# The gammas' broadcast load of an attention kernel, issued behind the mask's first read

## The chip, the cores and the metric

The kernel runs on the 8 NeuronCores of one Trainium2 chip, every core with the same program and an eighth of the batch. The cores don't talk to each other. A core has the engines TensorE (PE), VectorE (DVE), ScalarE (ACT), GpSimd (POOL) and SyncE (SP), each with its own instruction stream, and 16 DMA engines. The metric is the device time in microseconds of the slowest core; less is better.

## The reference

Two blocks run one after the other on `x` and `ctx_1024`, both 64 x 128 x 256 in float32 (batch, positions, features). The first has three transformer layers with 8 heads: layer 0 over the context, layer 1 over `x`, and layer 2 with the queries and keys of layer 1's result and the values of layer 0's. The second is a cross attention with 16 heads. What matters here is the attention of the first block:

```python
scores = einsum('bhqd,bhkd->bhqk', q, k) / sqrt(dk)
sc = softmax(where(dam, scores, NEG)) * src_mask * dam
distcum, disttot = cumsum(sc, -1), sum(sc, -1, keepdims=True)
dist = sqrt(clip((disttot - distcum) * abs(j - i), 0, None))
gamma = -softplus(gammas)            # one number per layer and head
te = clip(exp(dist * gamma), 1e-5, 1e5)
scores = softmax(where(dam & src_mask, scores * te, NEG))
```

`dam` is a Toeplitz mask per layer and head: one row of bits, decided by `alphas` and `gumbel_E`, shifted by one place from query to query. `gammas` are 3 x 8 numbers.

## The kernel before

A core has 8 batch entries in 4 groups of 2. The work is cut into steps (projections, scores, maxima, exponentials and so on) for each group and layer, and each engine works off a list of steps written out by hand (`TENSOR_PLAN`, `SCALAR_PLAN`, `VECTOR_PLAN`, `POOL_PLAN`, `SYNC_PLAN`). Engines meet through semaphores alone. Ahead of its list every engine runs a setup of its own, in program order, and this case lies in that setup.

SP's setup (L750 on) is the function `setup`. It issues the load of `dam` (L752) and of the first group's `ctx_f` (through `load`, L738), then the gammas' load (L755). This is one row of 48 float32 numbers, read 128 times, so that each partition has a copy: 24 KB. Then SP waits until VectorE has decided the mask's rows (`dam_ready`), writes them to DRAM (L758, 12 KB), waits until that write has landed (`dam_out`), and reads them back as overlapping windows, one shift per partition (`bring_dam`, L700). The windows of layer 0 come in two halves: `bring_dam(sp, 0, 0)` on SP's queue and `bring_dam(act, 0, 1)` on ACT's, 96 KB each, on one semaphore (`toeplitz_in[0]`). Behind it SP issues the first `x_f` (L738), the padding mask (L762), weights (L692), the windows of layers 1 and 2, and later the norms' rows and the FFN weights. Before the FFN weights of layer 2 it waits for POOL (`biases_zeroed`) and for VectorE's `fold` (`rows_ready`).

VectorE's setup (L1166 to L1213) decides the mask's rows (L1173 to L1176), scales the bias of the keys (L1179), and then waits for the gammas (L1181). Behind this wait, in program order: the sign and the positive part of the gammas (L1182 to L1184), the positions, head masks, later keys and the chain of the cumulative sum (L1188 to L1209), and the end of the gammas' work (L1212, L1213). Then its list begins, with the eviction of the first keys `k_f` (L634), the first maximum (L1224), and the first distance, which is the first to use the finished gammas (L1236).

ACT's setup waits for `gamma_ready` (L1073), for the softplus (L1074, L1076); its list of exponentials comes behind. POOL's setup waits for `gamma_ready` (L1380) before it clears the row biases (L1381) and the padding bias (L1382).

TensorE's list begins with the first keys' projection, seven warm-up matmuls without a result (L1005), and the first scores: four matmuls that put the mask's windows into PSUM (L859; they wait for `toeplitz_in[0]`), then the products of `k_f` with itself (L873; they wait for VectorE's eviction). L915 is the first matmul of the first attention product of group 0, some 32 us later.

Of the kernel before, what the change touches and what calls it, by code (L numbers as in the profile page):

```python
# [33 lines left out]
P = 128  # L34
# [4 lines left out]
L, H, DFF = 3, 8, 1024  # L39
# [8 lines left out]
UH = 8  # L48
# [198 lines left out]
def steps_of(table):  # L247
    yield from table
# [142 lines left out]
def build(nc, t):  # L391
# [5 lines left out]
    with ExitStack() as ctx:  # L397
        def sb(name, shape, dt=F32):
            return ctx.enter_context(nc.sbuf_tensor(name, shape, dt))

        def sem(name):
            return ctx.enter_context(nc.semaphore(name))
# [25 lines left out]
        gam = sb("gam", [P, 2, L * 2 * UH])  # L428
# [30 lines left out]
                    for places in TOKEN_BUFFERS}  # L459
# [28 lines left out]
        dam_loaded, gammas_in, rows_in, pads_in, cols_in, pad_bias_in, norms_in = (  # L488
            sem(n) for n in ("dam_loaded", "gammas_in", "rows_in", "pads_in", "cols_in", "pad_bias_in",
                             "norms_in"))  # L490
# [65 lines left out]
        def read_out(eng, g, *steps):  # L556

            for i in range(GEN_BANKS):
                mine = [gen_order[i].upto(g, step) for step in steps if GEN_BANK[g, step] == i]
                if mine:  # L560
                    wait(eng, gen_free[i], max(mine))

        def take(eng, g, step):

            i = GEN_BANK[g, step]
            wait(eng, gen_full[i], gen_order[i].upto(g, step))
            return gen_ps[i], gen_free[i]
# [122 lines left out]
        def bring_small(eng, i):  # L690
            first, n = SMALL_W_LOADS[i]
            eng.dma_start(small_w[:, first:first + n], t["small_w"][:, first:first + n]).then_inc(small_w_in[i], 16)  # L692

        def bring_dam(eng, l, bank):

            h, rows_ = l * H + bank * H // 2, slice(bank * HALF, (bank + 1) * HALF)
            first, windows = h * 2 * S + S - HALF - (HALF - 1), dam_bias[l][rows_].rearrange("p i c s -> p (i c) s")
            if WINDOW[l] == SEG:
                src = bass.AP(dam_rows_dram.tensor, first, [[1, HALF], [2 * S, H // 2], [1, SEG]])
                eng.dma_start(windows, src).then_inc(toeplitz_in[l], 16)  # L700
                return
            for early in range(2):
                src = bass.AP(dam_rows_dram.tensor, first + early * HALF, [[1, HALF], [2 * S, H // 2], [1, S]])
                eng.dma_start(windows[:, :, early * S:(early + 1) * S], src).then_inc(toeplitz_in[l], 16)
# [16 lines left out]
        @block.sync  # L721
        def _(sp):
            def load(g, name):

                order, slots = load_order[name], LOAD_SLOTS[name]
                last = order.last(g, ("load", name), slots)
                if last is not None:
                    users = {"ctx_f": [("k", 0), ("v", 0), ("kx",), ("vx",)], "x_f": [("k", 1), ("v", 1)],
                             "ctx_t": [("o", 0)], "x_t": [("o", 1)], "pad_mask": [("kx",)]}[name]
                    if name in ("ctx_f", "x_f"):  # L730
                        for step in users:
                            take(sp, last[0], step)
                    else:
                        read_out(sp, last[0], *users)
                slot = LOAD_SLOT[g, name]
                dst = {"ctx_f": ctx_f, "x_f": x_f, "ctx_t": ctx_t, "x_t": x_t, "pad_mask": pad_mask}[name][:, slot]
                src = bass.AP(t["pad"].tensor, g * T, [[0, P], [1, T]]) if name == "pad_mask" else t[name][g]
                sp.dma_start(dst, src).then_inc(loaded[name][slot], 16)  # L738

            def store(g):  # L740
                sp.wait_ge(tok_done, tok_order.upto(g, ("tok", 3, 1)))
                sp.dma_start(t["out"][g], out_t[:, :, :]).then_inc(out_done, 16)

            def bring_ffn(l):
                sp.dma_start(up_w[l][:, :, :], t["up"][FFN_LAYERS.index(l)]).then_inc(up_w_in[l], 16)
                sp.dma_start(down_w[l][:, :, :], t["down"][FFN_LAYERS.index(l)]).then_inc(down_w_in[l], 16)

            steps = steps_of(SYNC)

            def setup():  # L750

                sp.dma_start(dam_in[:, :, :, :], t["dam"]).then_inc(dam_loaded, 16)  # L752
                early = [next(steps) for _ in range(EARLY_LOADS)]
                load(early[0][0], early[0][1][1])
                sp.dma_start(gam[:, 0, :], bass.AP(t["gammas"].tensor, 0, [[0, P], [1, L * 2 * UH]])).then_inc(gammas_in, 16)  # L755

                sp.wait_ge(dam_ready, 1)
                sp.dma_start(dam_rows_dram, dam_rows[:, :]).then_inc(dam_out, 16)  # L758
                sp.wait_ge(dam_out, 16)
                bring_dam(sp, 0, 0)  # L760
                load(early[1][0], early[1][1][1])
                sp.dma_start(pads[:, :], t["pad"]).then_inc(pads_in, 16)  # L762
                bring_small(sp, V_W)
                for bank in range(2):
                    bring_dam(sp, 1, bank)
                for g, step in early[2:4]:
                    load(g, step[1])
                bring_small(sp, X_W)
                bring_small(sp, O_W)
                sp.dma_start(rows[:, :], t["rows"]).then_inc(rows_in, 16)  # L770
                for bank in range(2):
                    bring_dam(sp, 2, bank)
                for g, step in early[4:]:
                    load(g, step[1])
                sp.dma_start(norms[:, :, :].rearrange("p n d -> p (n d)"),
                             bass.AP(t["norms"].tensor, 0, [[0, P], [1, 2 * NORMS * D]])).then_inc(norms_in, 16)
                bring_ffn(0)

                sp.wait_ge(biases_zeroed, 1)
                sp.wait_ge(rows_ready, 1)  # L780
                for i in range(3):
                    sp.dma_start(row_bias[i:i + 1, :, :], rows_parts[:, i, :]).then_inc(rows_out, 16)
                bring_small(sp, LATE_W)
                sp.wait_ge(pads_ready, 1)
                for i in range(3):
                    sp.dma_start(pad_parts_dram[i].rearrange("(b s) -> b s", b=B), pads_parts[:, i, :]
                                 ).then_inc(pads_out, 16)
                sp.wait_ge(pads_out, 16 * 3)
                for first in (0, HALF):
                    sp.dma_start(pad_bias[first:first + 3, :], pad_parts_dram).then_inc(pad_bias_in, 16)  # L790
                bring_ffn(2)

            setup()
            for g, step in steps:
                if step[0] == "load":
                    load(g, step[1])
                else:
                    store(g)
            sp.wait_ge(out_done, 16 * GROUPS)
# [700 lines left out]
```

## Time and profile before

| | us |
|---|---|
| median of 3 runs | 385.8 (385.61 to 385.84) |
| the profiled execution | 386.0 |
| its span, slowest core (core 1) | 384.3 |
| spans of the eight cores | 380.9 to 384.3 |
| TensorE, busy on core 1 | 364.1 |
| VectorE, busy on core 1 | 341.9 |
| ACT, busy on core 1 | 310.6 |

The span runs from a core's first instruction to its last. All times of rows are in us from that core's start. "Granted clock" is the mean share of TensorE's full clock that it was granted in a stretch.

### The profile page before, as it was taken

The page shows a single profiled execution, that of the slowest core. Times are in us where ns is not written, and L with a number is a line of the kernel's source. Part 1 is how long each engine was busy: PE and PEld are TensorE (multiplying, and loading weights), DVE is VectorE, ACT ScalarE, POOL GpSimd, SP SyncE. Part 2 cuts the span into 40 slices and gives each one's busy share as a digit, 9 for nine tenths or more (in the row PEclk, how much of TensorE's full clock was granted, in tenths as well). Part 3 has the DMA queues.
Part 4 walks back from the last instruction along what each step waited for, and adds up shares of the span by engine and source line. Part 5 has one row for each costly group of instructions (what it writes and reads, how often), then busy time and mean ns, then how long its engine had stood idle before and what let it go on. Part 6 is the DMA issues. An engine that isn't in the chain of part 4 may idle for free.

```text
span 384.3 us, 10051 instructions; the slowest of 8 cores (380.9 to 384.3 us)
## 1 busy us (share of the span) xinstructions
PE 364.1 (95%) x3544; PEld 276.8 (72%) x3544; DVE 341.9 (89%) x888; ACT 310.6 (81%) x1269; POOL 107.5 (28%) x236
## 2 busy tenths in 40 slices
PE   8599799999999999999999999999999999999992
PEld 4476476787778778866778788788778866787561
DVE  3789989999999999999999999899999888717883
ACT  4179989899999969889999999967878798274780
POOL 4003031323422061343211352330623242103421
PEclk9799989999999999999999999999999999999999
DMA  2899961040000100000000200000000000000001
GB/s 69 180 230 204 333 214 37 3 96 3 2 3 3 53 17 29 1 3 2 3 2 3 84 1 2 2 4 2 0 29 3 0 2 2 2 1 2 1 29 55
DMA packets 7756, 16.36 MB, mean 43 GB/s; under 512 B 3138, under 2 KB 3710, under 8 KB 6940
## 3 DMA queue, kind: packets, MB, share of 16 engines
q1 hardware_dynamic: 7004, 15.10, 13.8%
q10 hardware_dynamic: 704, 0.64, 0.8%
q8 instruction: 28, 0.46, 0.5%
q14 instruction: 20, 0.16, 0.1%
HBM read 14.66 MB, written 1.07 MB: 41 GB/s over the span
## 4 chain that ended last, share of the span: by engine, by line
PE 48%; DVE 37%; ACT 7%; issue 4%; DMA 1%; POOL 1%; SPq 0%; DVEq 0%; POOLq 0%; ACTq 0%
PE gen_ps L827 12%; DVE X L1246 7%; PE gen_ps L997 6%; PE gen_ps L947 5%; DVE E L1233 4%; PE gen_ps L835 4%; PE gen_ps L901 3%; PE scores_ps L883 3%; ACT X L1085 3%; DVE tok L1325 3%; DVE X L1259 3%; PE scores_ps L873 3%; DVE nm L1224 2%; DVE res L1298 2%; ACT E L1085 2%
## 5 line engine op out<-in xcount | busy, mean ns | idle before, releaser
L1085 ACT ACTIVATE X<-X,nm 128x128 f32<-128x128 f32 x192 | 69.2, 371 | 7.9 <-DVE nm L1268 7.7
L1085 ACT ACTIVATE E<-scores_ps,nm 128x128 f32<-128x128 f32 x192 | 67.3, 377 | 9.2 <-DVE nm L1224 9.0
L1398 POOL TENSOR_TENSOR X<-X,later_keys 128x256 f32<-128x256 f32 x48 | 35.3, 757 | 106.0 <-DVE X L1259 106.0
L827 PE MATMUL gen_ps<-f_buf,up_w 128*128 128x256 f32 x256 | 58.5, 382 | 0.2 <-DVE f_buf L622 0.2
L997 PE MATMUL gen_ps<-down_w,hidden 128*128 128x256 f32 x256 | 57.9, 380 | 0.0
L1224 DVE TENSOR_REDUCE nm<-scores_ps 128x8 f32<-128x1024 f32 x40 | 48.4, 1213 | 5.5 <-PE scores_ps L873 3.9
L827 PEld LDWEIGHTS gen_ps<-f_buf,up_w 128*128 128x128 f32 x256 | 47.4, 190 | 7.9 <-issue 1.1
L997 PEld LDWEIGHTS gen_ps<-down_w,hidden 128*128 128x128 f32 x256 | 47.7, 190 | 6.9 <-DVE hidden L652 0.2
L1246 DVE SCALAR_TENSOR_TENSOR X<-E,rz,pos_f 128x128 f32<-128x128 f32 x192 | 47.2, 315 | 0.7
L1085 ACT ACTIVATE XX<-scores_ps,nm 128x128 f32<-128x128 f32 x128 | 45.1, 393 | 3.1 <-DVE nm L1224 2.1
L1085 ACT ACTIVATION_READ_ACCUMULATOR E<-scores_ps,nm 128x1 f32 x192 | 41.7, 217 | 0.0
L1233 DVE TENSOR_TENSOR_SCAN E<-chain,E 128x768 f32<-128x768 bf16 x24 | 40.9, 1704 | 0.0
L1085 ACT ACTIVATION_READ_ACCUMULATOR X<-X,nm 128x1 f32 x192 | 37.8, 197 | 0.0
L1415 POOL TENSOR_SCALAR rz_wide<-rz 128x128 f32<-128x128 f32 x40 | 13.7, 356 | 68.0 <-DVE rz L1273 64.8
L1085 ACT ACTIVATION_READ_ACCUMULATOR XX<-scores_ps,nm 128x1 f32 x128 | 29.7, 232 | 0.0
L873 PE MATMUL scores_ps<-k_f 32*64 32x128 f32 x768 | 28.2, 286 | 0.7 <-DVE k_f L634 0.7
L1115 ACT ACTIVATE X<-X,root_floor 128x768 f32<-128x768 f32 x24 | 22.9, 954 | 5.6 <-DVE X L1246 5.4
L873 PEld LDWEIGHTS scores_ps<-k_f 32*64 32x64 f32 x768 | 22.1, 139 | 6.4 <-issue 5.4
L615 ACT COPY probs_f<-gen_ps 128x384 f32<-128x384 f32 (+1 forms) x41 | 21.1, 529 | 5.5 <-PE gen_ps L901 3.5
L947 PE MATMUL gen_ps<-small_w,att_f 128*128 128x256 f32 x96 | 24.6, 386 | 0.9 <-issue 0.7
L1259 DVE SCALAR_TENSOR_TENSOR X<-X,scores_ps 128x512 f32<-128x512 f32 (+1 forms) x48 | 24.2, 546 | 0.9 <-ACT X L1125 0.9
L615 DVE COPY probs_f<-gen_ps 128x384 f32<-128x384 f32 (+1 forms) x39 | 23.4, 605 | 0.8 <-PE gen_ps L901 0.3
(141 smaller groups left out, 759.4 us busy)
## 6 DMA issues: line engine op xcount, KB each, us to landing
up_w<-in_up SPq DMA_DIRECT2D x2, 1024.0 KB, 11.1
down_w<-in_down SPq DMA_DIRECT2D x2, 1024.0 KB, 13.2
small_w<-in_small_w SPq DMA_DIRECT2D x3, 512.0 KB, 10.6
norms<-in_norms SPq DMA_DIRECT2D x1, 1536.0 KB, 12.0
small_w<-in_small_w SPq DMA_DIRECT2D x1, 1280.0 KB, 8.1
ctx_f<-in_ctx_f SPq DMA_DIRECT2D x4, 256.0 KB, 3.4
x_f<-in_x_f SPq DMA_DIRECT2D x4, 256.0 KB, 3.5
ctx_t<-in_ctx_t SPq DMA_DIRECT2D x4, 256.0 KB, 5.7
```

Of the source, the lines that this page charges most:

```text
L615: last = copy(probs_f[:, P_SLOT[g, u], half * n:(half + 1) * n], ps[:, 0:n])
L827: mm = nc.tensor.matmul(ps[:, i * T:(i + 1) * T], w[:, k, c * P:(c + 1) * P], src[:, k, :], start=(k == 0), stop=(k == C - 1))
L873: mm = nc.tensor.matmul(out[halves[b], bank * BANK + at:bank * BANK + at + S], k[head, c, first:first + HALF], k[head, c, b * S:(b + 1) * ...
L947: nc.tensor.matmul(out, att[:, c, b, :], w[:, c, :], start=(c == 0), stop=False)
L997: nc.tensor.matmul(out, hidden[:, f, b * S:(b + 1) * S], down_w[l][:, f, :], start=(f == 0), stop=False)
L1085: a = nc.scalar.activation(dst[:, to:to + n], src[:, at:at + n], ACT.Exp, bias=minus_max[:, h:h + 1], accum_out=sums[:, h:h + 1])
L1115: nc.scalar.activation(x, x, ACT.Ln, bias=root_floor[:, :]).then_inc(ln_done, 1)
L1224: nc.vector.tensor_reduce(nm1[:, UNIT[g, u], :], unit_heads(scores_ps[SLOT[g, u]][:, :]), AX_X, ALU.max, negate=True).then_inc(max1_done, 1)
L1233: nc.vector.tensor_tensor_scan(e, chain[FIRST_KEY_MASK[l]][:, ::-1], e, 0.0, ALU.mult, ALU.add).then_inc(scan_done, 1)
L1246: ins = nc.vector.scalar_tensor_tensor(out=X[:, p, first:first + n], in0=E[:, E_SLOT[g, u], first + 1:first + n + 1], scalar=rz1[:, UNIT[g ...
L1259: ins = nc.vector.scalar_tensor_tensor(out=part, in0=part, scalar=1e-5, in1=scored[:, :, early, 0:HALF if early else S], op0=ALU.max, op1= ...
L1398: ins = nc.gpsimd.tensor_tensor(part, part, later, ALU.add)
```

## The change

One line of SP's `setup` moves: the gammas' load is issued behind `bring_dam(sp, 0, 0)` instead of ahead of the wait for `dam_ready`. Its size, its source and its semaphore stay as they are.

```diff
                 load(early[0][0], early[0][1][1])
-                sp.dma_start(gam[:, 0, :], bass.AP(t["gammas"].tensor, 0, [[0, P], [1, L * 2 * UH]])).then_inc(gammas_in, 16)
 
                 sp.wait_ge(dam_ready, 1)
                 sp.dma_start(dam_rows_dram, dam_rows[:, :]).then_inc(dam_out, 16)
                 sp.wait_ge(dam_out, 16)
                 bring_dam(sp, 0, 0)
+                sp.dma_start(gam[:, 0, :], bass.AP(t["gammas"].tensor, 0, [[0, P], [1, L * 2 * UH]])).then_inc(gammas_in, 16)
                 load(early[1][0], early[1][1][1])
```

## Rows read from the trace of the kernel before

**Rows 1.** The page's shares of the span on core 1: busy us, instructions.

```profile
PE 364.1 (95%) x3544; PEld 276.8 (72%) x3544; DVE 341.9 (89%) x888; ACT 310.6 (81%) x1269; POOL 107.5 (28%) x236
```

**Rows 2.** The cores: span and mean granted clock of each.

```profile
core 1: 384.3 us, clock 0.985
core 2: 380.9 us, clock 0.988
core 3: 383.5 us, clock 0.984
...
core 5: 382.7 us, clock 0.987
```

**Rows 3.** Chain of waits, core 1, first 20 us: start, length, what.

```profile
1.67 5.50 DMA gam<-in_gammas
...
13.15 0.89 DVE k_f L634 x2
14.04 0.04 issue
14.08 1.98 PE scores_ps L873 x32
```

**Rows 4.** Timeline of core 1, SP's issues: start, length, line, tiles.

```profile
1.67 0.42 SPq L755 DMA_DIRECT2D gam<-in_gammas  x1
4.83 0.32 SPq L758 DMA_DIRECT2D dam_rows<-hidden  x1
7.38 0.69 SPq L700 DMA_DIRECT2D dam_bias<-dam_rows  x1
8.11 0.74 SPq L738 DMA_DIRECT2D x_f<-in_x_f  x1
```

**Rows 5.** DMA issues, core 1, first 16 us: KB, us to landing.

```profile
x_f<-in_x_f SPq DMA_DIRECT2D x1, 256.0 KB, 7.1
...
dam_bias<-dam_rows ACTq DMA_DIRECT2D x1, 96.0 KB, 5.5
...
gam<-in_gammas SPq DMA_DIRECT2D x1, 24.0 KB, 5.5
```

**Rows 6.** DMA issues, core 1, of 6 to 8 us alone.

```profile
dam_bias<-dam_rows SPq DMA_DIRECT2D x1, 96.0 KB, 4.3
```

**Rows 7.** Timeline of core 1, VectorE and TensorE: idle time before in brackets.

```profile
7.20 0.19 DVE L1182 TENSOR_SCALAR hidden<-gam 128x48 f32<-128x48 f32 x1 [2.10 <-DMA gam<-in_gammas]
...
12.98 0.41 PE L859 MATMUL scores_ps<-dam_bias,turned_bf 64*64 64x512 bf16 x4 [4.09 <-DMA dam_bias<-dam_rows]
...
45.96 0.44 PE L915 MATMUL gen_ps<-ident,rz_wide 128*128 128x128 f32 x2 [1.58 <-ACT probs_f L615]
```

**Rows 8.** Timeline of core 2, VectorE, SP and TensorE.

```profile
5.30 0.19 DVE L1182 TENSOR_SCALAR hidden<-gam 128x48 f32<-128x48 f32 x1 [0.38 <-DMA gam<-in_gammas]
6.15 0.69 SPq L700 DMA_DIRECT2D dam_bias<-dam_rows  x1
12.17 1.22 PE L873 MATMUL scores_ps<-k_f 32*64 32x128 f32 x32 [1.54 <-DVE k_f L634]
...
44.12 0.44 PE L915 MATMUL gen_ps<-ident,rz_wide 128*128 128x128 f32 x2 [1.57 <-ACT probs_f L615]
```

**Rows 9.** Timeline of core 3, VectorE and TensorE.

```profile
6.36 0.19 DVE L1182 TENSOR_SCALAR hidden<-gam 128x48 f32<-128x48 f32 x1 [1.01 <-DMA gam<-in_gammas]
...
12.68 0.41 PE L859 MATMUL scores_ps<-dam_bias,turned_bf 64*64 64x512 bf16 x4 [2.62 <-DMA dam_bias<-dam_rows]
13.24 1.98 PE L873 MATMUL scores_ps<-k_f 32*64 32x128 f32 x32
...
46.71 0.44 PE L915 MATMUL gen_ps<-ident,rz_wide 128*128 128x128 f32 x2 [1.58 <-ACT probs_f L615]
```

**Rows 10.** Timeline of core 5, TensorE, the first scores.

```profile
14.00 1.72 PE L873 MATMUL scores_ps<-k_f 32*64 32x128 f32 x32 [0.63 <-DVE k_f L634]
```

**Rows 11.** Core 1 in stretches: stretch, length, busy us, clock, DMA share, GB/s.

```profile
10.00:30.00 20.00, 16.33 (x119) 12.73 (x120) 15.78 (x47) 10.68 (x42) 0.44 (x1) 0.83 0.91 199
```

**Rows 12.** Core 3 in the same stretch.

```profile
10.00:30.00 20.00, 17.24 (x116) 13.23 (x116) 14.34 (x41) 9.93 (x40) 0.00 (x0) 0.74 0.81 192
```

## The prediction

> **What bounds the kernel now.** I read the shares first: TensorE is busy for 95% of the span and VectorE for 89% [rows 1]. Every engine's order is written out by hand, so an engine that starts late has hardly any idle time to catch up in. Next the cores: the time is that of the slowest, core 1 with 384.3 us, against 380.9 on core 2 [rows 2]. All cores run the same program, so what differs between them is a free experiment. Last the chain of waits at the start of core 1 [rows 3]. It is carried by the gammas' load from 1.67 us to its landing 5.50 later, then by VectorE's setup up to the eviction of k_f at 13.15, then by the first scores at 14.08. VectorE sits idle for 2.10 us before its first use of the gammas at 7.20, and the load ended that idle time [rows 7]. The gammas are therefore already the last arrival of the start-up.
>
> **How a late gamma reaches the end.** From the first use of the gammas to the first scores it takes 14.08 - 7.20 = 6.88 us on core 1 [rows 3, 7], 12.17 - 5.30 = 6.87 on core 2 [rows 8] and 13.24 - 6.36 = 6.88 on core 3 [rows 9]. The three landings differ by 1.9 us and this distance doesn't. VectorE runs the whole block behind its wait in program order, most of which has nothing to do with gammas (positions, later keys, the scan's chain), and k_f's eviction stands at the end of it. So: first scores = first use of the gammas + 6.88, unless the mask's windows land later than that.
>
> From there to the end I compare cores. Core 1 starts its scores 1.91 us after core 2 and its first L915 transposes, some 32 us on, are 45.96 - 44.12 = 1.84 later [rows 3, 7, 8]. Core 5 starts 14.00 - 12.17 = 1.83 later and ends 382.7 - 380.9 = 1.8 later [rows 2, 8, 10]. A late start passes on whole. Core 3 starts 1.07 later, but is 46.71 - 44.12 = 2.59 behind at L915 and 2.6 at the end [rows 2, 8, 9]: 1.5 more than its start explains. Its granted clock is 0.74 in the stretch from 10 to 30 us where core 1 has 0.83 [rows 11, 12]. At levels of 1.2 and 2.4 GHz that is 10.4 us at the lower one against 6.8. TensorE was waiting before the scores on both. Core 1 shows its own 384.3 - 380.9 - 1.91 = 1.5 of excess later, between L915 and the end. So a late core may or may not carry a **clock term** of about 1.5 us, and with several late cores the slowest one usually does.
>
> **The change part by part.** (a) *The load leaves its old place.* Between its issue at 1.67 and the write of the mask's rows at 4.83 SP waits for VectorE's rows anyway [rows 4], so the 0.42 us of issue was free and nothing is issued sooner. What could improve is the write. It took from 4.83 to 7.38 on core 1, where the gammas landed just before it, at 7.17 [rows 3, 4]; on core 2 SP went on at 6.15 [rows 8]. If the gammas held it up, that is up to 7.38 - 6.15 = 1.2 us on such a core and nothing on the others. I take 0, since another late core decides then (see the sum).
>
> (b) *The load is issued behind the mask's first read.* That read is issued at 7.38 on core 1 and takes SP 0.69 us, so the load goes out at 8.11, where x_f's load was [rows 4]: 6.4 us later than now. On core 2 it can't be issued before 6.15 either, which is past the 5.30 at which the gammas are already in use [rows 8]. No version of the move lets them come earlier.
>
> (c) *When it lands.* No row shows this load at this place, so I bound it. Upper end: x_f, which will be next behind it in SP's queue, is issued at 8.11 and needs 7.1 us, landing at 15.2 [rows 4, 5]. Lower end: the round trip of the small write just ahead, 7.38 - 4.83 = 2.55 us on core 1 and, by SP going on 7.38 - 6.15 = 1.2 sooner there, about 1.3 on core 2 [rows 4, 8]; that gives 9.4 to 10.7. Between them lies the queue: the two halves of the mask's read share a semaphore and land 4.3 and 5.5 us after 7.38, at 11.7 and 12.9 [rows 5, 6]. TensorE's wait for them ended at 12.98 [rows 7], on core 3 at 12.68 [rows 9]. The gammas stand behind one half in the same queue, with a quarter of its bytes (24 KB against 96). In the trace of before they didn't overtake either: with ctx_f ahead of them in SP's queue they took 5.5 us. I take the later half's landing plus 0.3 us for their own packets: 13.2 on core 1, 13.0 on core 3. That is the nearest row; the 0.3 is my choice between 0 and the 2.3 up to x_f's landing.
>
> The Trainium skill ("DMA: Bandwidth & Descriptors", section "Anatomy of one DMA — SWDGE (gpsimd) path") puts a DMA on that path at about 2.0 us fixed plus its bytes over 436 GB/s. By that the load would land some 2.06 us after its issue, and the sum would be about 389.0, an estimate from that page. The trace disagrees so far: the same load took 5.5 us at its old place [rows 5].
>
> (d) *The sum.* First scores on core 1 at 13.2 + 6.88 = 20.1 instead of 14.08, on core 3 at 13.0 + 6.88 = 19.9 instead of 13.24. By core 2's measure the span is 380.9 + (20.1 - 12.17) = 388.8, and 390.3 with the clock term. Core 3 by its own: 383.5 + 6.6 = 390.1. If (a) makes core 1 faster by 1.2, core 3 still ends there. The profiled execution took 386.0, so 1.7 lies outside its span; it is 0.2 above the median of 385.8. So 390.3 + 1.7 - 0.2 = **391.8 us**.
>
> (e) *What else the move touches.* Everything behind the load on SP's queue is issued about 0.46 us later: x_f, the pads, the V weights, the later masks, and the FFN weights at the end. Their users stand behind the first scores in each engine's order, and those move by 6 us, so their slack grows; were the cover gone, it would cost 0.5. *ACT* waits for the gammas' sign and softplus parts (L1073) with all its exponentials queued behind, but the first of these waits for the first scores anyway. *POOL* waits at L1380 ahead of clearing the row biases, which SP needs only behind the first FFN weights; that wait is followed by one on VectorE's fold, which moves along. *VectorE* has the costly wait: queued behind it are the whole position setup, k_f and the first maximum, and TensorE waits for k_f.
>
> **Rivals.**
> 1. *The gammas don't queue behind the mask's read.* They land after a round trip of their own, 2.55 or 1.3 us from 8.11. Core 1's scores then start at 10.7 + 6.9 = 17.6 or 9.4 + 6.9 = 16.3, 3.5 or 2.3 us later than now, so 386.0 + 3.5 - 0.2 = 389.3 or 388.1. For it: 24 KB is little, and the write shows such trips. Against it: the 5.5 us of the same load now. The fixed cost that the Trainium skill's page states, above, would bring this case.
> 2. *The gammas land with x_f, not with the mask.* Both queues are filled at that moment by large loads, and x_f needs until 15.2. Scores at 22.1: 380.9 + 9.9 + 1.5 + 1.7 - 0.2 = 393.8. For it: rows this small landed slowly before. Against it: they stand ahead of x_f in the queue.
> 3. *Not slower: the delay is absorbed.* TensorE has 20 us without a matmul in its span and warm-up matmuls with no result; if the delay were taken out of these, the end would stay at 385.8 to 386.0. It decides by whether the distance between first scores and L915 shrinks by the whole 6 us. Against it: on cores 1 and 2, 1.91 us at the scores are still 1.84 at L915, and core 5 carries all its lateness to the end. The warm-ups are fixed work in TensorE's order, and what follows is set by VectorE's and ACT's work on the scores. A gain would need the gammas earlier, which (b) excludes, or the write's 1.2 us to decide, which it can't while VectorE's wait lasts longer.
>
> **How the numbers follow.** The forecast with its own range, 390.3 (no clock term) to 393.0 (0.9 us more for the packets or one more clock step): 0.77. Rival 1, 388.1 to 389.3: 0.13. Rival 2, near 393.8: 0.06. Rival 3: 0.04. The likeliest gives 391.8. For 8 in 10 the range reaches into rivals 1 and 2, for the landing is the one term with no row of its own: 388.6 to 393.8. A measurement of this kernel can tell about 0.2% (0.8 us) from no change. All cases but rival 3 are slower by more: slower 0.96, same 0.03, faster 0.01.
>
> **What the profile of the changed kernel would show.** Right: SP's issue of the gammas near 7 us (8 on a late core); the idle time before L1182 ended by the gammas' load and grown from 2.1 to about 8 us on the slow core; L1182 at 12.5 to 13.5 there, just behind the end of TensorE's wait for the mask; first scores 6.88 after it; all cores later at L915 by their delay at the scores, give or take the clock term. (c) is wrong if L1182 starts well before the mask's windows land (rival 1) or more than a microsecond behind (rival 2). The passing-on is wrong if the cores' spans grow by less than their first scores. (a) shows as a time from the write's issue to the first read that is near 1.3 us on every core. What would make the whole prediction wrong: first scores that no longer follow L1182 by 6.88.

## The result, and the profile after

The changed kernel takes **392.4 us** (median of 7 runs) against 385.6 before: a ratio of 1.018, 95% interval 1.016 to 1.020. It is 6.8 us slower. The forecast was 391.8 in a range of 388.6 to 393.8. On the shared chips some executions were disturbed, some of their cores being slower by 16 us and more; these are left out below, and where a kernel keeps only one run for its time, the text says so. The profiled execution took 395.06, the longest of the six that are left, and lies above the forecast's range; the other five lie between 391.4 and 392.5. All rows of the changed kernel come from that one execution.

The page's shares of busy time, core 7, which is now the slowest (before, [rows 1]):

```profile
PE 365.0 (93%) x3544; PEld 276.9 (70%) x3544; DVE 341.6 (87%) x888; ACT 310.3 (79%) x1269; POOL 107.4 (27%) x236
```

The busy times are those of before to within 1 us. The work is the same and the span is longer: nearly all of the 9 us from 384.3 to 393.3 is waiting. The cores of the changed kernel, span and mean granted clock (before, [rows 2]):

```profile
core 1: 389.2 us, clock 0.976
...
core 4: 388.9 us, clock 0.980
...
core 7: 393.3 us, clock 0.971
```

No core is below 388.7, where 380.9 was the shortest, so the loss isn't one straggler's. The chain of waits of core 7 over its first 25 us (before, [rows 3]; start, length, what):

```profile
5.21 1.40 DMA dam_rows<-hidden
...
7.35 8.98 DMA gam<-in_gammas
...
22.29 0.89 DVE k_f L634 x2
...
23.22 1.96 PE scores_ps L873 x29
```

The same load carries the chain as before, from a later place and for longer: issued at 7.35, landed at 16.33. Core 7's timeline shows the rest (before, [rows 4, 7]; idle time before an instruction in brackets):

```profile
7.35 0.73 SPq L760 DMA_DIRECT2D gam<-in_gammas  x1
8.12 0.43 SPq L738 DMA_DIRECT2D x_f<-in_x_f  x1
...
12.62 0.64 PE L859 MATMUL scores_ps<-dam_bias,turned_bf 64*64 64x512 bf16 x4 [2.82 <-DMA dam_bias<-dam_rows]
...
16.35 0.19 DVE L1182 TENSOR_SCALAR hidden<-gam 128x48 f32<-128x48 f32 x1 [10.79 <-DMA gam<-in_gammas]
...
56.53 0.44 PE L915 MATMUL gen_ps<-ident,rz_wide 128*128 128x128 f32 x2 [1.57 <-ACT probs_f L615]
```

VectorE idles 10.79 us for the gammas. The mask's windows were there at 12.62; the gammas came 3.7 us behind them. From L1182 to the first scores it is 23.22 - 16.35 = 6.87 us, the distance of before. Core 4, one of the early ones, has it too, 18.82 - 11.95 = 6.87:

```profile
9.86 0.41 PE L859 MATMUL scores_ps<-dam_bias,turned_bf 64*64 64x512 bf16 x4 [0.63 <-DMA dam_bias<-dam_rows]
...
11.95 0.19 DVE L1182 TENSOR_SCALAR hidden<-gam 128x48 f32<-128x48 f32 x1 [7.06 <-DMA gam<-in_gammas]
...
18.82 1.99 PE L873 MATMUL scores_ps<-k_f 32*64 32x128 f32 x32 [8.55 <-DVE k_f L634]
...
52.05 0.44 PE L915 MATMUL gen_ps<-ident,rz_wide 128*128 128x128 f32 x2 [1.57 <-ACT probs_f L615]
```

The DMA issues of core 7's first 16 us (before, [rows 5, 6]; KB, us from issue to landing):

```profile
x_f<-in_x_f SPq DMA_DIRECT2D x1, 256.0 KB, 9.6
...
dam_bias<-dam_rows ACTq DMA_DIRECT2D x1, 96.0 KB, 5.9
...
gam<-in_gammas SPq DMA_DIRECT2D x1, 24.0 KB, 9.0
```

The 24 KB of the gammas needed nearly as long as the 256 KB of x_f behind them. TensorE's granted clock from 10 to 30 us on core 7 (before, [rows 11, 12]):

```profile
10.00:30.00 20.00, 7.42 (x78) 5.40 (x79) 10.69 (x32) 3.48 (x18) 2.52 (x2) 0.56 0.67 167
```

It is 0.56, where core 1 had 0.83 before. With the levels 1.2 and 2.4 GHz, 17.6 of these 20 us were at the lower one. TensorE's warm-ups had ended at 9.8, and between then and 23.22 it did nothing but the four matmuls at 12.62.

### The profile page after: what moved, and what is told of

The parts are those of the page before. It is cut to its first block, busy times and chain, and to the rows that moved or that the text cites. A ratio compares the mean times of both kernels' runs of the same rounds, so it can differ in the third digit from the quotient of the medians.

```text
span 393.3 us, 10051 instructions; the slowest of 8 cores (388.7 to 393.3 us)
## 1 busy us (share of the span) xinstructions
PE 365.0 (93%) x3544; PEld 276.9 (70%) x3544; DVE 341.6 (87%) x888; ACT 310.3 (79%) x1269; POOL 107.4 (27%) x236
## 4 chain that ended last, share of the span: by engine, by line
PE 47%; DVE 36%; ACT 7%; issue 4%; DMA 3%; POOL 1%; SPq 0%; DVEq 0%; POOLq 0%; ACTq 0%
PE gen_ps L827 11%; DVE X L1246 7%; PE gen_ps L997 6%; PE gen_ps L947 5%; DVE E L1233 4%; PE gen_ps L835 4%; PE gen_ps L901 3%; PE scores_ps L883 3%; ACT X L1085 3%; DVE X L1259 3%; DVE tok L1325 3%; PE scores_ps L873 3%; DVE nm L1224 2%; DMA gam<-in_gammas 2%; DVE res L1298 2%
## 6 DMA issues: line engine op xcount, KB each, us to landing
up_w<-in_up SPq DMA_DIRECT2D x2, 1024.0 KB, 10.4
```

## The experiments

Theory A is that of the prediction: the load costs through what VectorE has queued behind its wait, one for one. Rival B: it costs through SP's queue, where everything behind it is issued later. Theories S and Q are about the landing itself, C and D about the clock, W about the write of the mask's rows; each is told where it is tested. Line numbers are each kernel's own.

**VectorE's wait moved, the load left at its new place.** In VectorE's setup and list:

```diff
-            dve.wait_ge(gammas_in, 16)
-            (the three gamma instructions, L1182 to L1184)
...
-            dve.wait_ge(act_step, 3)
-            (the last two, L1212 and L1213)
...
+                if step[0] == "dist" and once("gamma_rest"):
+                    gamma_rest()        # the last two, with their wait
...
                     read(dve, True, g, step)
+                    if once("gamma_signs"):
+                        gamma_signs()   # the first three, with their wait
```

> The changed kernel, with VectorE's wait for the gammas and the three instructions behind it moved from ahead of the position setup to behind the eviction of the first k_f, and the last two gamma instructions to just ahead of the first distance. Theory A (the load costs its time only through what VectorE has queued behind its wait): k_f is evicted near 10 to 11 us whatever the gammas do, first scores follow the mask's windows at 10 to 13.5, and the time falls from 392.4 to 385 to 387. Rival B (the move costs through SP's queue: x_f, pads, weights and the later masks are issued late and the DMA engines are shared differently): the time stays at 391 to 393, as the DMAs are untouched.

Measured: 385.9 us (one run), spans of 380.1 to 384.1. Core 5, the slowest:

```profile
8.57 0.88 DVE L634 TENSOR_SCALAR k_f<-gen_ps,cols 128x256 f32<-128x256 f32 x2 [0.21 <-PE gen_ps L827]
...
11.27 0.41 PE L859 MATMUL scores_ps<-dam_bias,turned_bf 64*64 64x512 bf16 x4 [1.21 <-DMA dam_bias<-dam_rows]
...
11.61 1.10 PE L873 MATMUL scores_ps<-k_f 32*64 32x128 f32 x32
...
15.44 1.22 DVE L1217 TENSOR_REDUCE nm<-scores_ps 128x8 f32<-128x1024 f32 x1
```

The gammas still come late there, in use at 14.9 us. But k_f is evicted at 8.57, and the first scores follow the mask's windows. The whole loss is gone, with every DMA issued at the place that the change gave it. Rival B falls. The first maximum (L1217 there) still stands behind the gammas on VectorE and starts at 15.44, close to the 16.13 of core 1 in the kernel before: the time is back at that kernel's, and no better. What is late next stands in the waits of the same core from 12 to 24 us (engine, line, what it waited for: us in total, times, longest):

```profile
DVE hidden L1326 <- DMA gam<-in_gammas: 5.4, 1, 5.4
PEld gen_ps L835 <- DMA small_w<-in_small_w: 5.1, 1, 5.1
PE gen_ps L835 <- DMA small_w<-in_small_w: 4.9, 1, 4.9
```

With the first scores early, TensorE stands 4.9 us for the V weights, which SP issues behind x_f; on six other cores 1.5 to 4.1 us, and on no core before or in the changed kernel. The cover that the prediction named for SP's later loads was real, and without it the loads show.

**The same move in the kernel before.** (The edit above, on the kernel before.)

> The same move of VectorE's gamma instructions, in the kernel before. Theory A: k_f is evicted near 10 to 10.5 us on every core instead of 11.2 to 13.2, first scores are set by the mask's windows alone on the late cores (12.7 to 13.4 instead of 13.2 to 14.1), 384.6 to 385.4. Rival B says nothing about VectorE's order: 385.6, no change.

Measured: ratio 0.9988 to the kernel before, interval 0.9973 to 1.0004: no difference that can be told, where A had expected up to 1 us. That is B's number; what parts the two theories is the run before this one. Now k_f is early on every core (8.3 to 9.0), yet the three slowest cores get their first scores at 13.6 to 13.9, because on these three the write of the mask's rows took 2.2 to 2.3 us instead of 1.3 to 1.4. Core 1:

```profile
4.79 0.32 SPq L758 DMA_DIRECT2D dam_rows<-hidden  x1
7.08 0.68 SPq L700 DMA_DIRECT2D dam_bias<-dam_rows  x1
...
13.85 1.98 PE L873 MATMUL scores_ps<-k_f 32*64 32x128 f32 x32
```

The mask's windows were the second to last arrival, hardly earlier than the gammas. On core 6 of the kernel before they were already the last: its first scores wait for them, until 13.38, 7.82 us after the first use of the gammas.

**Other doses.** The load one place earlier than in the changed kernel, then one place later:

```diff
                 sp.dma_start(dam_rows_dram, dam_rows[:, :]).then_inc(dam_out, 16)
+                sp.dma_start(gam[:, 0, :], ...)      # the first kernel
                 sp.wait_ge(dam_out, 16)
                 bring_dam(sp, 0, 0)
-                sp.dma_start(gam[:, 0, :], ...)
                 load(early[1][0], early[1][1][1])
+                sp.dma_start(gam[:, 0, :], ...)      # the second kernel
```

> A dose between the two kernels: the gammas' load is issued behind the write of the mask's rows and ahead of the wait for it, so near 5.2 us instead of 1.7 or 7.3. Theory A: the load lands near 7.5 to 9 us, first scores follow its first use by 6.88 us at 14.5 to 16, and the time is 386.5 to 388.5. Rival B: nothing behind the wait for the write is issued later than in the kernel before, so 385.6 to 386.1.

> A larger dose: the gammas' load is issued one place later still, behind the first x_f load. Theory A: it lands behind x_f, at 13 to 18 us, first scores 6.88 us later at 20 to 25, and the time is 393 to 396 (slowest core). Rival B: x_f is issued earlier than in the changed kernel and everything behind stays, so 391.5 to 392.5 or a little less.

Measured: 388.4 us (one run) and 394.9, ratio 1.024, interval 1.021 to 1.027. Behind the write the load takes 2.8 to 4.0 us and is in use at 8.2 to 9.1; behind x_f at 12.9 to 15.8. Core 1 of the first, and the slowest of the second, core 4:

```profile
9.06 0.19 DVE L1182 TENSOR_SCALAR hidden<-gam 128x48 f32<-128x48 f32 x1 [4.17 <-DMA gam<-in_gammas]
...
15.93 1.98 PE L873 MATMUL scores_ps<-k_f 32*64 32x128 f32 x32 [5.20 <-DVE k_f L634]
```

```profile
15.83 0.19 DVE L1182 TENSOR_SCALAR hidden<-gam 128x48 f32<-128x48 f32 x1 [10.28 <-DMA gam<-in_gammas]
...
22.70 1.56 PE L873 MATMUL scores_ps<-k_f 32*64 32x128 f32 x24 [10.64 <-DVE k_f L634]
```

Again 6.87 us each. Both times lie inside A's expectations and outside B's.

**What makes the load slow.** SP waits for the gammas before it goes on; ACT holds its weights back; both:

```diff
                 sp.dma_start(gam[:, 0, :], ...)
+                sp.wait_ge(gammas_in, 16)            # SP holds
...
             bring_dam(act, 0, 1)
-            bring_small(act, 1)
             act.wait_ge(gamma_ready, 1)
+            bring_small(act, 1)                      # ACT holds
```

> The changed kernel with one wait more: SP waits for the gammas to land before it issues x_f and everything behind it. What makes the load land 5 to 9 us after its issue? Theory S (it shares the DMA engines with the big loads issued right behind it on both queues): taking SP's away brings the landing from 11.9 to 16.4 us down by 1 to 3 us on most cores, and the first use and the first scores with it. Theory Q (only what stands ahead of it in its queue, the mask's read, holds it up): the landings stay at 12 to 16.

> The changed kernel with ACT's second weight load (256 KB) moved behind ACT's wait for the gammas, so that ACT's queue holds nothing but its half of the mask's read while the gammas are on their way. Theory S: landings come down by 0.5 to 2 us. Theory Q: they stay at 12 to 16.

> Both holds together: behind the mask's read no load of any size is in flight beside the gammas. Theory S: the gammas land within about 0.5 us of the mask's windows, 3 to 4 us after their issue, at 10 to 11.5 us on every core, first scores at 17 to 18.4, and the slowest span is 386.5 to 388.5. Theory Q: landings at 12 to 16, span as in the changed kernel.

Measured, each one run: 391.4, 391.3 and 391.1 us, too near the 391.4 to 392.5 of the changed kernel for the times alone to decide; the landings do. From issue to landing the load takes 5.0 to 9.0 us in the changed kernel (median 5.9), 4.2 to 6.0 with SP holding (5.5), 4.6 to 5.4 with ACT holding (4.9), and with both 3.1 to 3.8 on seven cores, 5.0 on core 5 (3.2). On core 6 of the last one:

```profile
6.82 0.68 SPq L760 DMA_DIRECT2D gam<-in_gammas  x1
...
9.84 0.41 PE L860 MATMUL scores_ps<-dam_bias,turned_bf 64*64 64x512 bf16 x4 [0.67 <-DMA dam_bias<-dam_rows]
10.00 0.33 SPq L738 DMA_DIRECT2D x_f<-in_x_f  x1
10.00 0.19 DVE L1183 TENSOR_SCALAR hidden<-gam 128x48 f32<-128x48 f32 x1 [5.04 <-DMA gam<-in_gammas]
```

With nothing large beside it the load comes into use 0.2 us behind the mask's windows on this core, within 0.4 on four others, and 0.7 to 1.0 behind on cores 3, 4 and 5. Theory S holds for both queues together: what stretched the load were the big loads issued right behind it, on SP's queue and on ACT's. With either queue's big loads left, most of the stretch stays; SP's hold alone did not bring the 1 to 3 us earlier on most cores that S had said (first use at 11.2 to 13.2, median 12.8 against 13.0). Theory Q, by which the landings stay at 12 to 16, falls on the seven cores at 10.0 to 10.8. Their spans come down to 386.1 to 387.9; core 5, whose load took 5.0 us all the same, ends at 389.4, above the range that S gave for the slowest. Why it took so long on this core stays open.

**The clock.** More warm-up matmuls ahead of the first scores in TensorE's list:

```diff
-    0.k.0 0.warm.1.7 0.scores.0.1 ...
+    0.k.0 0.warm.1.45 0.scores.0.1 ...
```

> The changed kernel with 45 instead of 7 warm-up matmuls between the first projection and the first scores, so that TensorE is busy until about 18 to 19 us instead of 9 to 10. Theory C (a part of the loss is TensorE's granted clock, low for longer because TensorE waits longer before the first scores): the granted clock of 10 to 30 us rises from 0.56 to 0.66 to over 0.9, the first scores take 1.1 us instead of 1.98, and the time falls by 1.5 to 4 us, to 388.5 to 391. Rival D (the later start is all): 391.5 to 392.5, or later by what the longer warm-up delays the earliest cores.

Measured: 391.8 and 392.9 us (two runs): no gain on the slowest core that can be told. Both lie above C's range and fit D's, which allowed for a little over 392.5. The cores tell more. On core 4 the wait that was left was short and the granted clock of 10 to 30 us is 1.00; its rows:

```profile
17.91 0.41 PE L859 MATMUL scores_ps<-dam_bias,turned_bf 64*64 64x512 bf16 x4
...
19.45 1.10 PE L873 MATMUL scores_ps<-k_f 32*64 32x128 f32 x32 [1.12 <-DVE k_f L634]
...
48.88 0.44 PE L915 MATMUL gen_ps<-ident,rz_wide 128*128 128x128 f32 x2 [1.57 <-ACT probs_f L615]
```

Its scores start 0.63 us later than on core 4 of the changed kernel, and L915 comes 52.05 - 48.88 = 3.17 earlier; the span is 385.6 against 388.9. So the low stretch costs a core 3.8 to 3.9 us behind its first scores. On the other seven TensorE still waited 1.5 to 3.1 us for k_f behind the warm-ups; their granted clock of 10 to 30 us was 0.83, on core 3 0.91, and they set the time. The first scores themselves came at 19.4 to 21.1, no earlier than on most cores of the changed kernel.

**What would be better than both.** The load behind the write, VectorE's gamma work behind k_f; then the same with 20 warm-ups:

> The load behind the write of the mask's rows (5.2 us) together with VectorE's gamma instructions behind the first k_f. Theory A (the wait's place on VectorE is what costs): the load lands at 8 to 9 us, about when k_f is evicted, so nobody waits for it any more; first scores are set by the mask's windows, 10.3 to 13 us, on every core; 383.5 to 385.5. If the place of the load itself cost something, the time would stay near that of the same place without the move on VectorE, 388.4.

> The kernel of the last run with 20 instead of 7 warm-up matmuls ahead of the first scores, which keep TensorE busy until about 12 to 13 us, when the last windows land. Theory C (TensorE's wait ahead of the first scores costs a stretch at the lower clock): granted clock of 10 to 30 us near 1.0 on most cores, spans of 378 to 381, time 380 to 383. Rival D (the clock costs nothing beside the start): 383.5 to 386, some early cores later by up to 2 us.

Measured: 384.9 us, ratio 0.9979 (0.9969 to 0.9989), and 384.0, ratio 0.9954 (0.9938 to 0.9971). Both beat the kernel before, by 0.2% and 0.5%. The gammas are in use at 9.1 to 10.2 us without anyone waiting, and the write takes 1.3 to 1.4 us on every core. Core 2 of the first and of the second, with its two stretches from 10 to 30 and from 40 to 60 us (the granted clock is the third number from the end):

```profile
13.07 1.98 PE L873 MATMUL scores_ps<-k_f 32*64 32x128 f32 x32
...
44.95 0.44 PE L915 MATMUL gen_ps<-ident,rz_wide 128*128 128x128 f32 x2 [1.57 <-ACT probs_f L615]
...
10.00:30.00 20.00, 17.36 (x124) 13.50 (x123) 13.95 (x40) 12.24 (x45) 3.01 (x3) 0.83 0.88 198
40.00:60.00 20.00, 17.28 (x194) 11.54 (x193) 18.48 (x50) 18.04 (x77) 4.86 (x9) 0.91 0.64 240
```

```profile
12.98 1.10 PE L873 MATMUL scores_ps<-k_f 32*64 32x128 f32 x32
...
43.12 0.44 PE L915 MATMUL gen_ps<-ident,rz_wide 128*128 128x128 f32 x2 [1.57 <-ACT probs_f L615]
...
10.00:30.00 20.00, 18.52 (x173) 13.42 (x172) 15.09 (x40) 14.04 (x48) 3.96 (x4) 1.00 0.96 208
40.00:60.00 20.00, 17.09 (x201) 11.62 (x200) 19.76 (x52) 19.29 (x85) 5.29 (x10) 1.00 0.54 181
```

The scores start within 0.1 us of each other; at L915 the second is 1.8 ahead and its span is 380.0 against 383.2. The granted clock goes with both steps: 0.83 against 1.00 from 10 to 30 us for the 1.8, and 0.91 against 1.00 from 40 to 60 for the other 1.4. From 10 to 30 us it is 1.00 on all eight cores of the second, as C had said, with spans of 378.4 to 381.7. The time itself fell by only 1.0 us, to 384.0, which is above C's 380 to 383 and inside the 383.5 to 386 of rival D.

Holding the big loads until the windows are in, on top of that:

```diff
                 bring_dam(sp, 0, 0)
+                sp.wait_ge(toeplitz_in[0], 32)
...
             bring_dam(act, 0, 1)
+            act.wait_ge(toeplitz_in[0], 32)
```

> The kernel of the last run, with SP and ACT each waiting for the mask's windows before they issue x_f and the second small weights. Theory S (the loads issued right behind the mask's read slow it): windows at 9.8 to 10.6 us on every core instead of up to 13, so first scores near 12 to 12.5 (behind the warm-ups) on all cores, time 379 to 382. Against it: x_f and the V weights land some 2 to 3 us later and the first V projection could wait for them, then 383 to 385.

Measured: 386.2 us, ratio 1.0023 to the kernel before (1.0011 to 1.0036). The objection in the expectation decides, and costs more than the 383 to 385 it had been given. The windows did come earlier: SP goes on behind its wait for them at 9.2 to 10.4 us on six cores, 11.0 and 11.6 on the others. Core 1, its waits from 12 to 50 us:

```profile
PE gen_ps L836 <- DMA small_w<-in_small_w: 4.9, 1, 4.9
```

Its first scores start early, at 12.01, and the V weights aren't there: they land at 19.3, where 17.2 was the latest of the kernel without the hold.

**The write of the mask's rows.** The kernel before with the load on ACT's queue:

```diff
-                sp.dma_start(gam[:, 0, :], ...)      # SP's setup
...
             act.dma_start(cols[:, :], t["cols"]).then_inc(cols_in, 16)
+            act.dma_start(gam[:, 0, :], ...)
```

> The kernel before with the gammas' load issued on ACT's queue behind the columns' load, near 1.7 us, instead of on SP's. Theory W (the gammas ahead of the write in SP's queue hold the write up on some cores): the write takes 1.3 to 1.4 us on all eight cores, where two or three of eight took 2.2 to 2.6 with the load ahead of it on SP's queue; the gammas land at 5.3 to 7 us as before; 384.8 to 385.6. Otherwise the 2.2 to 2.6 us appear again on two or three cores, 385.6.

Measured: 385.4 us, ratio 0.9995 (0.9985 to 1.0005): no change. The write takes 1.3 to 1.4 us on five cores and 2.2, 2.3 and 1.9 on cores 3, 5 and 6. Core 5:

```profile
1.69 0.45 ACTq L1061 DMA_DIRECT2D gam<-in_gammas  x1
...
4.86 0.32 SPq L757 DMA_DIRECT2D dam_rows<-hidden  x1
...
6.94 0.19 DVE L1182 TENSOR_SCALAR hidden<-gam 128x48 f32<-128x48 f32 x1 [1.98 <-DMA gam<-in_gammas]
...
7.11 0.67 SPq L700 DMA_DIRECT2D dam_bias<-dam_rows  x1
```

Theory W falls as it was put: it isn't the order within SP's queue. Over the profiled executions of all kernels, with the load ahead of the write (three kernels, 24 cores) eight writes took 1.9 to 2.6 us; with it behind (eleven kernels, 88 cores) none took over 1.83, and 85 took 1.47 or less. The Trainium skill ("DMA: Bandwidth & Descriptors", section "Issuing engines are not separate DMA queues") says that DMAs run on the same 16 engines and interleave, whichever engine started them; that a load from ACT's queue went with the slow writes of SP's (cores 3, 5 and 6 above) is in line with it. What holds the two up together stays open.

## Why the prediction was right, and where it wasn't

- **What bounds the start, and the 6.88 us: right.** First scores follow the first use of the gammas by 6.86 to 6.89 us on every core of every kernel with VectorE's order of before, but for four on which the mask's windows came later, as the prediction allowed (core 6 of the kernel before, cores 1, 3 and 5 with the load on ACT's queue: 7.2 to 8.2). Moving VectorE's wait alone took the loss away.
- **Passed on whole: right.** In the kernels with VectorE's old order the slowest cores line up (all numbers of a row from its profiled execution):

| kernel (slowest core) | first use of the gammas | first scores | span | time |
|---|---|---|---|---|
| before (core 1) | 7.20 | 14.08 | 384.3 | 386.0 |
| both hold (core 5) | 12.54 | 19.41 | 389.4 | 391.1 |
| behind x_f (core 4) | 15.83 | 22.70 | 392.9 | 394.7 |
| changed kernel (core 7) | 16.35 | 23.22 | 393.3 | 395.1 |

  From the first row to the last the span grows by 9.0 us for 9.15 us of later gammas.
- **The clock term: right in size.** By the prediction's measure, 380.9 plus the lateness of the first scores against core 2 of before, core 7 would end at 380.9 + 11.05 = 391.95; it ended at 393.3, 1.35 more; over the eight cores it is 0.5 to 1.5. That all of the low stretch is worth 3 to 4 us, and not only the 1.5 by which late cores differ, came from the warm-up runs. The prediction left open why core 1 of before shows its 1.5 only behind L915. The profile has it: core 1 has a second stretch at a lower clock, from 40 to 60 us, and core 2 doesn't.

```profile
40.00:60.00 20.00, 17.24 (x192) 11.25 (x190) 18.47 (x50) 18.06 (x77) 4.85 (x9) 0.91 0.70 255
```

```profile
40.00:60.00 20.00, 16.95 (x199) 11.49 (x199) 19.77 (x52) 19.30 (x85) 5.03 (x9) 1.00 0.56 197
```

  The kernel before fits on all its cores. With 0.83 from 10 to 30 us and 1.00 from 40 to 60 (cores 0, 2, 5 and 7) a core ends within 0.1 us of what its first scores say; with one of the two lower, 0.74 (cores 3 and 6) or 0.91 (core 1), 1.3 to 1.5 us later. Core 4, with 0.91 in both, ends within 0.1 again.
- **(a), the write: taken at 0, measured at up to 1.2.** It took 1.33 to 1.41 us on all eight cores of the changed kernel. The mask's read, and the load behind it, went out that much sooner than on core 1 before. The mask's windows gained less: they came at 9.7 to 12.8 us against 10.2 to 13.0, on four cores behind 12 with a quick write too. VectorE's wait outlasted them everywhere, as the prediction said.
- **(b), the issue: right**, 6.89 to 7.35 us; the 8.11 of the sum was that of a slow write.
- **(c), the landing: this step failed; it is the term that was mis-sized.** The prediction put the gammas 0.3 us behind the mask's windows, on core 1 5.1 us from their issue, taking the queue ahead of them as all that held them. They came into use 0.9 to 3.7 us behind the windows, 5.0 to 9.0 from their issue, most on the slowest core. On six of eight cores that is over the microsecond that the prediction had named as the sign of rival 2. The holds show why: the loads issued behind them on SP's queue and beside them on ACT's stretched them, and with both held back the load took 3.1 to 3.8 us on seven cores. It is the mechanism of rival 2: the gammas landed 0.5 to 1.8 us ahead of x_f, at 16.33 on core 7. Rival 2's 393.8 lies between the median of 392.4 and the 395.1 of the profiled execution. Of the two ends that bounded the landing, 1.3 to 2.55 and 7.1 us from the issue, the far one was the nearer, and two cores went past it.
- **(d), the sum: close, and that is partly luck.** Two errors stood against each other: the load was issued 0.8 to 1.2 us ahead of the 8.11 and the windows came ahead of the 12.9 that the sum started from, and the gammas came later behind them. On six cores the first scores lie at 18.8 to 20.5, around the forecast's 20.1; on cores 0 and 7 at 21.5 and 23.2. With 23.2 in place of 20.1 the sum gives 394.9, and that execution took 395.1. In the other executions, of which there is no trace, the slowest spans were 389.6 to 390.8 where 390.3 was forecast. Two sums beside the forecast are slightly off: 0.9 us more than 391.8 is 392.7 and not 393.0, and a landing 2.06 us after 8.11 gives 388.8 and not 389.0.
- **(e), the cover of SP's later loads: right; its price once gone was not measured by itself.** It was put at 0.5 us for an issue 0.46 later. Where experiments made the first scores early, TensorE waited up to 4.9 us for the V weights; but with the load at its old place it waited for them too, 1.3 to 2.9 us on five cores.
- **Rivals 1 and 3 didn't come.** The fixed cost plus bytes of the Trainium skill's page ("DMA: Bandwidth & Descriptors", section "Anatomy of one DMA — SWDGE (gpsimd) path") would, as an estimate, have landed the load 2.06 us after its issue. That section is about GpSimd's path, and this load went by a queue that the profile lists as hardware_dynamic. It took 5.0 to 9.0 us, 3.1 at best at this place with nothing large beside it, and 2.8 at best behind the write.

## What to carry to other kernels

Ask of a load that is moved who waits for it first and what that engine has queued behind the wait in program order: here five instructions of 0.2 us needed the load, and 6.88 us of VectorE's setup, k_f and the first scores stood behind it. The cheaper cure was to move the wait to where the data is needed; after it the load's place was worth 1 us at most (385.9, 385.5 and 384.9 at three places). And price a small load by what is issued behind it as well as ahead, on every queue: behind the mask's read 24 KB took 3.1 to 3.8 us on seven of eight cores with nothing large behind it, and 5.0 to 9.0 in front of 768 KB on its own queue and beside 256 KB on the other.

## What the runs showed that I had not expected

- A 24 KB load's time from issue to landing ranged from 2.8 us (behind the write, ahead of the mask's read) to 9.0 (ahead of the big loads), with loads on the *other* queue counting as much as those on its own (4.2 to 6.0 us with SP's held, 4.6 to 5.4 with ACT's).
- A 12 KB write took 1.9 to 2.6 us on a third of the cores (8 of 24) when the gammas' 128 short rows were in flight just ahead of it, from either queue, and at most 1.47 on 85 of 88 otherwise.
- Useless matmuls were worth 1 us: 13 more of them, with the first scores starting at the same time, and the granted clock at 1.00 instead of 0.83, brought a core 3.2 us forward (383.2 to 380.0), and the kernel from 384.9 to 384.0.
